# Self-attention taken batch by batch in a perceiver block, with the first batch's output projection and normalisation inside the last cross-attention stage

### What does this kernel compute?

```python
x = x + xattn(layernorm(x), ctx, mask)      # 16 heads of 32, 128 queries and 2048 keys in each of 2 batches
x = x + attn(layernorm(x))                  # causal self-attention, 16 heads of 32, 128 tokens a batch
x = x + ffn(layernorm(x))                   # top 2 of 8 experts, and one shared expert
# attn: q, k, v = x @ W.T + b; softmax(q k.T * scale, causal) v; @ Wo.T + bo
```

### What was edited?

The list of steps now also holds everything up to the third normalisation. During the last stage, at steps 22 to 25, the four matmul pairs of the first batch's output projection are issued one at a time into score bank 1; at 27 to 30 its residual, statistics and normalisation follow. Behind the stage one list, self_order, alternates the batches: q, k and v are projected for each batch alone (128 columns in q and k), the second batch's projections stand among the first batch's heads, and the parts of the first expert's weights are split into hi and lo between heads. Each head's transposes go back into the bank of its scores, and ScalarE, not VectorE, copies them out. The two bias additions to x1 move to GpSimd, the copies of the transposed second normalisation to ScalarE. The weights of k and v get memory of their own, free before the last stage ends, and are loaded with that of q. The arithmetic is the same.

The core of the diff (dispatch on TensorE and VectorE, self_k and self_v, which follow self_q, and the removed bodies of the other engines, which the kernel before shows, are left out):

```diff
+FIRST_BATCH_AT = {22: [("oproj_part", 0)], 23: [("oproj_part", 1)], 24: [("oproj_part", 2)], 25: [("oproj_part", 3)],
+                  26: [("sqrt_table", 0)], 27: [("stats", (1, 0))], 28: [("rstd", (1, 0))], 30: [("apply", (1, 0))]}
...
+                if s + 1 == STAGES:
+                    out += FIRST_BATCH_AT.get(g, [])
                 out += products * (not at_end)
             out += [("O", g) for g in range(STAGE_STEPS - LAG, STAGE_STEPS)]
-            return out + (ends if s + 1 == STAGES else [])
+            return out + (self_order if s + 1 == STAGES else [])
+        self_order = [
+            ("xT", (1, 0)), ("rb", STAGES - 1), ("normalise", STAGES - 1), ("q", 0), ("fold", STAGES - 1), ("k", 0),
+            ("oproj", 1), ("split_e", 0), ("stats", (1, 1)), ("rstd", (1, 1)), ("apply", (1, 1)), ("v", 0), ("ss", 0), ("ss", 1),
+            ("xT", (1, 1)), ("se", 0), ("ss", 2), ("se", 1), ("sr", 0), ("ss", 3), ("se", 2), ("sr", 1), ("q", 1),
+            ("se", 3), ("sr", 2), ("sT", 0), ("split_e", 1), ("k", 1), ("sr", 3), ("sT", 1), ("sO", 0), ("v", 1), ("sT", 2),
+            ("sO", 1), ("ss", 4), ("split_e", 2), ("sT", 3), ("sO", 2), ("se", 4), ("ss", 5), ("sO", 3), ("sr", 4), ("se", 5),
+            ("ss", 6), ("sr", 5), ("se", 6), ("ss", 7), ("sr", 6), ("se", 7), ("oproj2", 0), ("sT", 4), ("sT", 5), ("sO", 4),
+            ("sr", 7), ("sT", 6), ("sO", 5), ("stats", (2, 0)), ("rstd", (2, 0)), ("sO", 6), ("sT", 7), ("sO", 7),
+            ("apply", (2, 0)), ("xT", (2, 0)), ("x3", 0), ("oproj2", 1), ("stats", (2, 1)), ("rstd", (2, 1)),
+            ("apply", (2, 1)), ("xT", (2, 1)), ("x3", 1)]
...
-        def oproj_bank(b):
-            return 3 if b == 0 else 1
+        OPROJ_BANK, XT_BANK = 1, 3
+        def self_bank(n):
+            return (2, 3, 0, 1)[n % HPC]
+        def self_out(b):
+            return O[:, :] if b == 0 else TP[:, 2, :]
+        def oproj2_bank(b):
+            return O[:, :] if b == 0 else S[:, 0, :]
+        def ln_bank(n, b):
+            return TP[:, b, :] if n == 2 else S[:, XT_BANK, :] if b == 0 else O[:, :]
...
+            for n, w in enumerate((swq, swk, swv)):
+                sp.dma_start(w[:, :, :], awT[n]).then_inc(late_w[1 + n], 16)
             sp.wait_ge(a_done, STAGES * OC)
-            for n, (w, src) in enumerate(((swk, awT[1]), (swv, awT[2]), (swo, awT[3]))):
-                sp.dma_start(w[:, :, :], src).then_inc(late_w[2 + n], 16)
+            sp.dma_start(swo[:, :, :], awT[3]).then_inc(late_w[4], 16)
...
+                    elif what == "oproj_part" and n == 0:
+                        pool.wait_ge(x1_in, 16)
+                        pool.wait_ge(row_in, 32)
+                        nc.gpsimd.tensor_tensor(x1[:, :, :], x1[:, :, :], rb_x[:, :].unsqueeze(1).to_broadcast([P, B, D]),
+                                                ALU.add).then_inc(bo_added, 1)
...
+            pool.wait_ge(ln_done, 2 * B)
+            nc.gpsimd.tensor_tensor(x1[:, :, :], x1[:, :, :], rb_a[:, :].unsqueeze(1).to_broadcast([P, B, D]),
+                                    ALU.add).then_inc(bo2_added, 1)
...
+            def transpose_x(n, b):
+                pe.wait_ge(ln_done, B * n + b + 1)
+                if n == 1:
+                    pe.wait_ge(exp_done, UNITS * STAGES)
+                    if b == 1:
+                        pe.wait_ge(o_out, GROUPS * STAGES)
+                elif b == 0:
+                    pe.wait_ge(sk_out, B)
+                else:
+                    pe.wait_ge(sv_out, B)
+                for ic in range(IC):
+                    mm = nc.tensor.transpose(ln_bank(n, b)[:, ic * P:(ic + 1) * P], xn[:, b, ic * P:(ic + 1) * P], ident[:, :])
+                mm.then_inc(xT_mm, 1)
...
+                if s == STAGES - 1:
+                    pe.wait_ge(x1_done, 1)
...
+            def oproj(b, ics=range(IC)):
+                for ic in ics:
+                    if ic == 0:
+                        if b == 0:
+                            pe.wait_ge(late_w[0], 16)
+                            pe.wait_ge(a_done, STAGES // B * OC)
+                            pe.wait_ge(exp_done, UNITS * STAGES - 1)
+                        else:
+                            pe.wait_ge(a_done, STAGES * OC)
+                    mm = nc.tensor.matmul(S[:, OPROJ_BANK, :], aT[:, ic, b * T:(b + 1) * T], wo_x[:, ic, :],
+                                          start=(ic == 0), stop=(ic == IC - 1))
+                    if ic == IC - 1:
+                        mm.then_inc(oproj_mm, 1)
+            def self_q(b):
+                pe.wait_ge(late_w[1], 16)
+                pe.wait_ge(xT_out, B + b + 1)
+                if b == 0:
+                    pe.wait_ge(pt_out, STAGES * STAGE_STEPS - 2)
+                else:
+                    pe.wait_ge(sq_out, 1)
+                for oc in range(IC):
+                    mm = plain(TP[:, 2, oc * T:(oc + 1) * T], lambda ic: swq[:, ic, oc * P:(oc + 1) * P],
+                               lambda ic: xnT[:, ic, b * T:(b + 1) * T])
+                mm.then_inc(sq_mm, 1)
...
+            def self_scores(n):
+                b, g = n // HPC, n % HPC
+                pe.wait_ge(sq_out, b + 1)
+                pe.wait_ge(sk_out, b + 1)
+                if n == 0:
+                    pe.wait_ge(causal_made, 2)
+                    pe.wait_ge(a_done, STAGES * OC)
+                elif n == 1:
+                    pe.wait_ge(xT_out, B + 1)
+                elif n == 2:
+                    pe.wait_ge(o_normed, STAGES)
+                elif n == 3:
+                    pe.wait_ge(x1_done, B)
+                else:
+                    pe.wait_ge(sT_out, n - HPC + 1)
+                bank = self_bank(n)
...
+            def self_transposes(n):
+                pe.wait_ge(ss_normed, n + 1)
+                for oc in range(IC):
+                    mm = nc.tensor.transpose(S[:, self_bank(n), oc * T:(oc + 1) * T], sc_s[:, n, oc, :], ident[:, :])
+                mm.then_inc(sT_mm, 1)
+            def self_times_v(n):
+                b, g = n // HPC, n % HPC
+                pe.wait_ge(sT_out, n + 1)
+                if n == 0:
+                    pe.wait_ge(sv_out, 1)
+                    pe.wait_ge(xT_out, 2 * B)
+                elif n == HPC:
+                    pe.wait_ge(sv_out, B)
+                    pe.wait_ge(sq_out, B)
+                for oc in range(IC):
+                    h = HPC * oc + g
+                    mm = nc.tensor.matmul(self_out(b)[g * HD:(g + 1) * HD, oc * T:(oc + 1) * T],
+                                          v_s[:, b, h * HD:(h + 1) * HD], pt_s[:, n % PTS, oc, :], start=True, stop=True)
+                mm.then_inc(so_mm, 1)
+            def self_oproj(b):
+                pe.wait_ge(late_w[4], 16)
+                pe.wait_ge(so_out, b + 1)
+                if b == 1:
+                    pe.wait_ge(sT_out, 2 * HPC - 1)
+                plain(oproj2_bank(b), lambda ic: a2T[:, ic, b * T:(b + 1) * T], lambda ic: swo[:, ic, :]).then_inc(oproj2_mm, 1)
...
-            self_v(0)
-            for n in range(HPC):
-                self_scores(n)
-            self_v(1)
-            for n in range(B * HPC):
-                self_transposes(n)
-                if n + HPC < B * HPC:
-                    self_scores(n + HPC)
-                if n == B * HPC - 1:
-                    self_oproj(0)
-                if n > 0:
-                    self_times_v(n - 1)
-            self_times_v(B * HPC - 1)
-            self_oproj(1)
-            transpose_x(2, xn)
...
+            def transposed_out(b):
+                act.wait_ge(xT_mm, B + b + 1)
+                nc.scalar.copy(xnT[:, :, b * T:(b + 1) * T],
+                               ln_bank(1, b).rearrange("p (c t) -> p c t", c=IC)).then_inc(xT_out, 1)
...
+            def self_probabilities_out(n):
+                act.wait_ge(sT_mm, n + 1)
+                if n >= PTS:
+                    act.wait_ge(so_mm, n - PTS + 1)
+                nc.scalar.copy(pt_s[:, n % PTS].rearrange("p c t -> p (c t)"), S[:, self_bank(n), :]).then_inc(sT_out, 1)
...
+                    elif what == "sqrt_table":
+                        nc.scalar.activation(std[:, 0:1], epsc[:, 0:1], ACT.Sqrt)
+                    elif what == "rstd":
+                        ln_sqrt(*n)
+                    elif what == "xT" and n[0] == 1:
+                        transposed_out(n[1])
+                    elif what == "fold" and s == STAGES - 1 and n == s:
+                        causal_parts()
+                    elif what == "k":
+                        self_keys_out(n)
+                    elif what == "split_e":
+                        split_e(0, 0, n)
+                    elif what == "se":
+                        self_exps(n)
+                    elif what == "sT":
+                        self_probabilities_out(n)
+                    elif what == "x3":
+                        rounded_x3(n)
...
+            def after_oproj(n, b):
+                if n == 1:
```

(204 more changed lines are left out.)

82 lines of the change are left out of this document (8 added, 74 removed).

### Where does the old version spend its time?

How to read it: one execution, slowest core, us unless ns; L and a number is a source line. 1 busy time by engine, 2 the same in 40 slices (tenths; PEclk the granted TensorE clock), 3 DMA queues, 4 the chain that set the end, 5 groups by cost and what they waited for, 6 DMA issues and landing times.

```text
span 626.0 us, 10660 instructions
## 1 busy us (share of the span) xinstructions
PE 587.1 (94%) x4174; PEld 537.0 (86%) x4174; DVE 415.1 (66%) x614; ACT 302.4 (48%) x540; POOL 84.2 (13%) x90
## 2 busy tenths in 40 slices
PE   3998999999999999999989998799979999999997
PEld 3997988999989999889989886576659899999996
DVE  6546788568787677885766885635366676676652
ACT  3224488214687124884125884334244555555431
POOL 4300730100901004601000002003100000000000
PEclk9997999999999999999989998897979999999999
DMA  7878812297512489320566701932003555454400
GB/s 270 231 206 191 210 41 91 68 233 204 138 68 64 124 216 241 91 86 15 136 147 150 242 0 41 385 135 67 1 12 124 201 179 203 166 193 164 171 1 34
DMA packets 34661, 86.70 MB, mean 139 GB/s; under 512 B 5389, under 2 KB 12557, under 8 KB 30360
## 3 DMA queue, kind: packets, MB, share of 16 engines
q1 hardware_dynamic: 25338, 66.25, 36.0%
q10 hardware_dynamic: 9280, 19.86, 10.3%
HBM read 59.33 MB, written 1.59 MB: 97 GB/s over the span
## 4 chain that ended last, share of the span: by engine, by line
PE 66%; DVE 18%; ACT 6%; DMA 4%; issue 3%; SPq 2%; ACTq 1%; DVEq 0%
PE TP L550 25%; PE O L550 9%; PE S L550 8%; DVE nmx L1117 7%; PE S L556 6%; PE O L678 5%; PE TP L663 5%; DVE pt L1192 4%; ACT pt L933 2%; PE S L637 2%; ACT prob L947 2%; PE TP L556 2%; SPq L383 2%; PE S L753 2%; DVE v_pk L1157 1%
## 5 line engine op out<-in xcount | busy, mean ns | idle before, releaser
L947 ACT ACTIVATE prob<-S,nmx 128x1024 f32<-128x1024 f32 x64 | 71.5, 1117 | 61.5 <-DVE nmx L1117 61.5
L1192 DVE TENSOR_TENSOR pt<-TP,pt 128x512 fp32r<-128x512 f32 x128 | 84.2, 684 | 18.6 <-ACT pt L933 18.4
L550 PE MATMUL TP<-c_hi,w_hi 128*128 128x256 f32 x256 | 76.4, 298 | 10.3 <-DVE c_lo L1080 10.3
L678 PE MATMUL O<-pt,v_pk 128*128 128x256 f32 x512 | 85.2, 295 | 0.7
L663 PE MATMUL TP<-ident,prob 128*128 128x128 f32 x512 | 75.7, 275 | 6.8 <-DVE pt L1192 5.4
L1117 DVE TENSOR_REDUCE nmx<-S 128x1 f32<-128x1024 f32 x64 | 77.7, 1214 | 0.0
L550 PE MATMUL TP<-c_lo,w_hi 128*128 128x256 f32 x256 | 74.9, 293 | 0.0
L550 PE MATMUL TP<-c_hi,w_lo 128*128 128x256 f32 x256 | 74.9, 293 | 0.0
L678 PEld LDWEIGHTS O<-pt,v_pk 128*128 128x128 f32 x512 | 69.6, 190 | 5.8 <-DVE pt L1192 3.1
L933 ACT CAST pt<-TP 128x512 fp32r<-128x512 f32 x128 | 70.1, 591 | 6.2 <-PE TP L663 4.9
L663 PEld LDWEIGHTS TP<-ident,prob 128*128 128x128 f32 x512 | 57.3, 140 | 12.5 <-DVE pt L1192 7.3
(11 more groups left out here) (163 smaller groups left out, 1236.3 us busy)
## 6 DMA issues: line engine op xcount, KB each, us to landing
eraw<-w SPq DMA_DIRECT2D x27, 1024.0 KB, 4.8
kst<-pt SPq DMA_DIRECT2D x192, 128.0 KB, 3.3
craw<-ctxT ACTq DMA_DIRECT2D x29, 512.0 KB, 3.7
wraw<-xwT ACTq DMA_DIRECT2D x8, 512.0 KB, 5.3
craw<-ctxT SPq DMA_DIRECT2D x3, 512.0 KB, 8.1
qst<-q_parts SPq DMA_DIRECT2D x18, 64.0 KB
prob<-xwT SPq DMA_DIRECT2D x1, 1024.0 KB, 9.0
q_parts<-prob SPq DMA_DIRECT2D x2, 512.0 KB, 4.3
```

Of the source, the lines that this page charges most:

```text
L550: mm = nc.tensor.matmul(out_ap, l, r, start=(ic == 0 and n == 0), stop=(ic == IC - 1 and n == 2))
L678: mm = nc.tensor.matmul(O[:, at:at + 2 * P], v_pk[:, kt, 2 * p:2 * p + 2, :, :].rearrange("p h n d -> p (h n d)"), pt_part(g, part)[:, pc] ...
L947: nc.scalar.activation(home(h), S[:, 2 * (u % 2):2 * (u % 2) + 2, :].rearrange("p n k -> p (n k)"), ACT.Exp, bias=nmx[one], accum_out=den[ ...
L1192: nc.vector.tensor_tensor(pt_part(n, 1), TP[:, n % TB, :], f32(pt_part(n, 0)), ALU.subtract).then_inc(pt_out, 1)
```

### How fast was the old version?

| what | value |
|---|---|
| median of 3 runs | 620.19 us (618.74 to 622.23) |
| profiled execution, its own time | 627.78 us |
| its span | 626.0 us |
| TensorE (PE) busy | 587.1 us, 94% |
| VectorE (DVE) busy | 415.1 us, 66% |
| ScalarE (ACT) busy | 302.4 us, 48% |
| GpSimd (POOL) busy | 84.2 us, 13% |
| granted TensorE clock, mean | 0.975 |
| HBM read | 59.33 MB |

### What was expected?

The prediction took TensorE to set the time where the change acts. Its terms, 4.0 + 4.0 + 0.5 + 1.7 - 3.5 - 1.2, summed to a 5.5 us gain, giving 614.5 us, range 608 to 620.

### Did it help?

The kernel now needs 0.7% more time.

The changed kernel takes 626.91 us (median of 12 runs, 624.92 to 629.17), the kernel before 622.42 us in the same comparison (12 runs, 618.74 to 624.59). The ratio is 1.007, 95% interval 1.0048 to 1.0092: slower, where a gain was forecast.

A forecast was written before the change was run, and what follows sets the result against it.

The forecast's parts named there:

- The front gap: Between last cross-attention stage and first self-attention projection: first batch's projections and second's normalisation overlap, saving 4 of 5.3 us idle.
- Taking the first batch's projection off the serial path: Behind the last stage: half of 8.11 us of output projection leaves, gaining 4.0 us; extra work in the stage charged 3.5.
- Last serial piece: Last output projection and normalisation before the experts: loses half of the 1.12 us of transposes, gaining 0.5 us.
- Projecting q and k for each batch alone: Self-attention q and k projections: 128 columns instead of 256, twice the weight loads, 15.77 us becomes perhaps 17, charge 1.2.
- Clock: Granted clock was 0.88 to 0.90 over front and middle; fewer gaps should give back an estimated 1.7 us.
- The case for the other side: In-order queues stall eight heads about 1 us each, extra stage work paid in full: 624 us; slower by over 0.5%: chance 0.07.

### Why was the prediction wrong?

The prediction gave 614.5 us, a gain of 5.5 us from 620.19; the measured ratio is 1.007, a loss of 4.5 us (622.42 to 626.91).

In the trace the forecast sum asks for 3.5 us more in the last cross-attention stage and 9.0 us less between the stage and the experts (the serial part). Measured were 5.1 us more and 4.4 us less.

**The main cause.** The change puts the rounding of the first expert weight ahead of the second batch's residual and normalisation in the in-order queues of ScalarE and VectorE. This program issues the load of that weight only once the last stage is over, and it goes out behind two other loads: issued at 394.03 us, landed at 402.59. Everything behind it in both queues waits, and TensorE, which had its other work done at 404.79, stands for 4.74 us. Two independent edits, each leaving the rest of the change as it is, show it. With the rounding moved behind the fourth exponential the kernel took 618.43 us, ratio 0.9958 to the kernel before (0.9918 to 0.9997). With the engines' order of work untouched and only the loads reordered, that weight first, it took 617.08 us, ratio 0.9932 (0.989 to 0.9974). Both took the idle time of TensorE between the stage and the experts from 12.2 to 6.9 us. In the kernel before the same weight landed no earlier (its rounding began at 402.17 us), but both normalisations were over by 398.4 us and TensorE had 15.8 us of projections ahead of it.

**The front gap, the step that failed.** The prediction counted 4 of the 5.3 us in which TensorE was idle between the stage and the first self-attention projection as saved. Right there it was right: TensorE is idle for 0.2 us of the 16.7 between 385.3 and 402.0. The failed step is its next clause, that the second batch's normalisation would run under the v projection and two score groups. That cover was there and ended at 404.79 us, but the normalisation ended at 409.5. The prediction did say that the steps which round the expert weights now sit in the same queues, and gave it no price: it never asked when their data land. The trace of the kernel before had it, ScalarE starting the rounding at 402.17 us after a wait of 4.2 us for the DMA.

**Taking the first batch's projection off the serial path: 4.0 us gained, 3.5 paid.** The gain was about right: the two projections took 8.11 us there before, the one that is left takes 3.60. The payment was mis-sized. The 32 steps of the stage went from 36.40 to 41.49 us, 5.1 us. With the matmuls alone in the stage they took 39.42, so the matmuls cost 3.0 us and the rest 2.1. The rest is a load of ScalarE's table and VectorE's residual, statistics and scaling, which delay the copies that TensorE waits for:

```profile
376.85 1.28 ACT L1114 ACT_TABLE_LOAD   x1
...
379.60 0.66 PE L708 MATMUL TP<-ident,prob 128*128 128x128 f32 x4 [0.69 <-DVE pt L1349]
...
381.79 0.66 PE L708 MATMUL TP<-ident,prob 128*128 128x128 f32 x4 [1.05 <-DVE pt L1349]
...
384.59 0.74 PE L723 MATMUL O<-pt,v_pk 128*128 128x256 f32 x4 [0.52 <-DVE pt L1349]
```

The prediction read 1.4 us of idle TensorE time at the stage's end as room; the matmuls used 0.5 us of the stage's idle time, and the steps of the other two engines added 1.8. With the rounding moved in both kernels and this work taken out of the stage again, the time was 616.59 us against 618.43, with overlapping intervals (0.988 to 0.9947 and 0.9918 to 0.9997). So this half of the change buys nothing that can be measured, and it isn't the loss either.

**Last serial piece: 0.5 us gained.** The prediction expected the last output projection, normalisation and transposes to get 0.5 us shorter. They got 0.6 us longer. The second batch's output projection now waits for the first batch's third normalisation: VectorE's copy of the heads' output (a2T) is over at 451.5 us, and the projection starts 1.4 us later, behind a scaling and four transposes.

```profile
450.79 0.69 DVE a2T L1327
451.59 0.56 DVE xn L1172
452.19 0.66 PE TP L610 x4
452.84 3.45 PE S L595 x8
```

From that copy to the experts it is 10.5 us (450.79 to 461.29) where it was 9.9 (454.11 to 464.00).

**Projecting q and k for each batch alone: 1.2 us paid.** Overcharged. At full clock a projection of one batch takes 3.57 us (32 matmuls), four of them 14.3 us; before, k of both batches took 7.07 us, so q and k 14.1. With the stretches of low clock that each trace has, the busy times are 16.8 and 16.0 us.

**Clock: 1.7 us back.** The prediction expected fewer gaps to raise the granted clock. In the changed kernel it was 0.91 over the serial part against 0.90.

**The case for the other side.** The prediction had a way to 624 us: the in-order queues stall the heads by about 1 us each, and the work in the stage is paid in full. The second half is near the truth. The first isn't: from 409.5 to 450.0 us, which holds nearly all of the heads' work, TensorE is idle for 0.9 us in all. The loss came by one wait ahead of the heads, which neither side of the prediction named.

**What stays open.** The stretches of the two traces add up to 1.2 us more for the changed kernel, its median to 4.5; the kernel before was profiled in an execution 5.4 us above its median, so the traces can't place the remaining 3.3 us. In the same way the two edits that move the rounding or its load gave 8 to 10 us in the medians and 3 to 4 in the spans (623.8 to 620.4 and 619.5); their profiled executions had a lower clock in the serial part than the changed kernel's (0.87 and 0.88 against 0.91). With the rounding moved, the last output projection alone took 5.02 us where the changed kernel's took 3.45.

The granted clock of each execution, on record beside its time, places more of it. Median times of executions with a like mean clock, us (number of executions):

| kernel | clock 0.977 or 0.978 | clock 0.988 or 0.989 |
|---|---|---|
| before (in the later comparisons) | 624.1 (7) | 618.8 (6) |
| changed | 626.9 (4) | none |
| rounding moved | 623.2 (3) | 616.2 (4) |
| that weight loaded first | 621.3 (1) | 617.1 (1) |

At a like clock the change loses 2.8 us, and moving the rounding wins 3.7 of TensorE's gap of 4.74 back. The rest goes with the clock: none of the changed kernel's 12 executions had over 0.984, while 7 of 10 with the rounding moved had 0.986 or more, and 10 of 29 of the kernel before. The clock depends in part on the kernel and the groups are small and from different comparisons, so this is a reading and not an experiment; why the clock was lower in the changed kernel is not shown.

### What carries over to other kernels?

When steps are merged into one list that several in-order engines follow, ask of each step that waits for a DMA when its data land, and what stands behind it: a step that costs nothing late in a queue can cost most of its wait at the head (here 4.74 us of TensorE for a wait of 6.3 us). Issue the load that a queue will wait for first, ahead of what is needed 40 us later. Don't take an engine's average idle time in a stage whose engines alternate step by step for room: here 3.5 us of matmuls cost 3.0, and a table load with some steps of VectorE, none of it TensorE's work, another 2.1. And compare executions of a like clock before reading a difference of a few us from two traces.

### What did the runs show of the hardware?

- A load of 1 MB behind others on the same queue lands later. The expert weight, issued 1.7 us after another load of 1 MB and 1.3 us after one of 256 KB, landed 8.5 us after its issue; issued first, 4.8 us. The Trainium skill, "DMA: Bandwidth & Descriptors", section "Two DMAs through the same engine are not ordered", says that within one queue of one DMA engine descriptors start in order; the two landings fit that.
- The load of ScalarE's table took 1.28 us in the stage. The Trainium skill, "ScalarE: Activation LUTs", section "What ACT_TABLE_LOAD costs", gives about 1283 ns for it, which agrees.
- TensorE's clock fell to its lower level (1.2 GHz) also without an idle gap. With the rounding of the expert weight moved behind the fourth exponential TensorE was busy for all of the 11.95 us below (and from 388 us on), and still the granted clock was 0.80 in them: full until 404 us, at the lower level from 405 on. Eight score matmuls took 2.07 us instead of 1.15. In the 4.74 us gap of the changed kernel it was 0.57. So the low clock behind the gap isn't a cost of the gap alone.

```profile
397.11:409.06 11.95, 11.95 (x50) 8.06 (x48) 5.22 (x10) 5.17 (x20) 3.40 (x2) 0.80 0.67 271
```
